# Cross attention and ternary FFN: load order, batch groups, statistics of x, and the layout of x and of the result

### What is the reference?

```python
x = x + xattn(layernorm(x), ctx, Wq, bq, Wk, bk, Wv, bv)   # 16 x 112 x 256, context 16 x 375 x 256
x = x + ffn(layernorm(x), weight, gamma, beta)

def xattn(xn, ctx, ...):
    q, k, v = xn @ Wq.T + bq, ctx @ Wk.T + bk, ctx @ Wv.T + bv
    return softmax(q @ k.T) @ v

def ffn(xn, weight, gamma, beta):
    y = xn * gamma + beta
    scale = max(abs(y)) / 127                 # one scale for all 16 batches
    yq = round(clip(y / scale, -127, 127)) * scale
    absw = abs(weight); mask = absw > 0.7 * mean(absw)
    alpha = sum(absw * mask) / max(sum(mask), 1)
    return yq @ (alpha * sign(weight) * mask).T
```

### Which lines change?

Loads are reordered on the queue. The groups of batches become 1, 1, 2, 4, 4, 4 (the first three in plain fp32), x comes in seven parts instead of five, and its normalising in units of 1, 1, 2, 2, ... batches. The weights `wqk` come in one load instead of two, with another order of columns. x is read from and the result written to the arguments' own layout (batch, row, column): each row of a batch is a piece of 1 KB, where before the batches of one part lay side by side. Statistics of x, normalising and transposing are put into other places of the engines' programs, the projection of the group of batch 1 is taken out of PSUM by VectorE, and the projections of the last two groups are done in one tick each.

```diff
-    GROUPS = [(0, 2), (2, 4), (4, 8), (8, 12), (12, 16)]
+    GROUPS = [(0, 1), (1, 2), (2, 4), (4, 8), (8, 12), (12, 16)]
-    PLAIN = 2
+    PLAIN = 3
-    X_PARTS = [(0, 2), (2, 4), (4, 8), (8, 12), (12, 16)]
+    X_PARTS = [(0, 1), (1, 2), (2, 4), (4, 6), (6, 8), (8, 12), (12, 16)]
+    X_UNITS = [(0, 1), (1, 2)] + [(b, b + 2) for b in range(2, B, 2)]
...
-        wqk_sb = sb("wqk_sb", [P, KD, 2 * D + 1])
+        wqk_sb = sb("wqk_sb", [P, 2 * W2 + KD])
...
-                sp.dma_start(x_sb[:, lo:hi, :].rearrange("p b d -> p (b d)"), xr[:, lo * D:hi * D]).then_inc(x_in[n], 16)
+                sp.dma_start(x_sb[:, lo:hi, :], x[lo:hi].rearrange("b s d -> s b d")).then_inc(x_in[n], 16)
...
             load_x(0)
-            load_wqk(0)
-            load_wqk(1)
+            sp.dma_start(wqk_sb[:, :], wqk).then_inc(wqk_in, 16)
+            load_x(1)
             load_ctx_t(0)
-            load_x(1)
+            load_x(2)
+            load_ctx(0)
             load_ctx_t(1)
-            load_ctx(0)
-            sp.dma_start(wv_sb[:, :], wv).then_inc(wv_in, 16)
+            sp.dma_start(wv_sb[:, :], wvf[:, 0:W2]).then_inc(wv_in, 16)
+            load_x(3)
+            load_ctx(1)
+            sp.dma_start(bv_all[:, :], bv.partition_broadcast(SQ)).then_inc(bv_in, 16)
             load_ctx_t(2)
-            sp.dma_start(bv_all[:, :], bv.partition_broadcast(SQ)).then_inc(bv_in, 16)
-            load_ctx(1)
-            load_x(2)
+            load_x(4)
+            load_ctx(2)
             load_ctx_t(3)
-            load_ctx(2)
+            load_ctx(3)
             load_ctx_t(4)
-            sp.dma_start(wf_sb[:, :], wf).then_inc(wf_in, 16)
-            load_ctx(3)
-            load_x(3)
+            sp.dma_start(wf_sb[:, :], wvf[:, W2:2 * W2 + 2 * KD]).then_inc(wf_in, 16)
+            load_x(5)
+            load_ctx(4)
             load_ctx_t(5)
-            load_x(4)
-            for b in range(4, B):
-                if b + 2 < B:
-                    load_ctx_t(b + 2)
+            load_ctx(5)
+            load_ctx_t(6)
+            load_x(6)
+            for b in range(6, B):
                 load_ctx(b)
+                if b + 1 < B:
+                    load_ctx_t(b + 1)
             for n, (lo, hi) in enumerate(PIECES):
                 sp.wait_ge(finished, n + 1)
-                sp.dma_start(out[:, lo * D:hi * D], out_sb[:, lo:hi, :].rearrange("p b d -> p (b d)")).then_inc(stored, 16)
+                sp.dma_start(out[lo:hi].rearrange("b s d -> s b d"), out_sb[:, lo:hi, :]).then_inc(stored, 16)
...
@@ TensorE @@
-            keep_warm(ps_z, 8)
+            keep_warm(ps_z, 9)
...
+            pe.wait_ge(wqk_in, 16)
+            for m in range(KD):
+                for k in range(KD):
+                    last = nc.tensor.matmul(ps_sc[m][:, 0:D], wq_sb[:, k, m * P:(m + 1) * P], wk_sb[:, k, :],
+                                            start=(k == 0), stop=(k == KD - 1))
+                last.then_inc(qk_in_psum, 1)
+                if m == 0:
+                    transpose_xn(0)
...
             project(0, 0)
             project(0, 1)
             scores(0)
-            scores(1)
             transpose_xn(1)
-
-            transpose_probs(0)
             project(1, 0)
             project(1, 1)
-            transpose_probs(1)
+            transpose_xn(2)
+
+            transpose_probs(0)
+            scores(1)
             context_of(0)
-
-            scores(2)
-            attend(0)
-            context_of(1)
-
-            scores(3)
-            transpose_xn(2)
-            transpose_probs(2)
-            attend(1)
-            transpose_xn(3)
-            transpose_z(0)
-            context_of(2)
             project(2, 0)
             project(2, 1)
 
+            transpose_probs(1)
+            attend(0)
+            scores(2)
+            context_of(1)
+
+            transpose_xn(3)
+            transpose_probs(2)
+            scores(3)
+            attend(1)
+            transpose_z(0)
+            transpose_xn(4)
+            context_of(2)
+
             transpose_probs(3)
             attend(2)
-            transpose_xn(4)
-            scores(4)
             transpose_z(1)
+            project(3, 0)
+            project(3, 1)
             context_of(3)
-            PROJECT_AT = {5: (3, 0), 6: (3, 1), 9: (4, 0), 10: (4, 1)}
-            XN_AT = {4: 5, 7: 6, 8: 7}
+            scores(4)
+            PROJECT_AT = {6: 4, 10: 5}
+            XN_AT = {4: 5, 5: 6, 8: 7, 9: 8}
...
@@ VectorE @@
+            def take_q(g, m):
+                lo, hi = GROUPS[g]
+                dve.wait_ge(qk_b_ready, 1)
+                dve.wait_ge(q_in_psum, KD * g + m + 1)
+                nc.vector.tensor_scalar(q_t[:, g % 2, m, 0:(hi - lo) * SQ], q_place(g, m), qk_b[:, m:m + 1], None, ALU.add)\
+                  .then_inc(q_ready[g], 1)
...
-            STATS_AT = {5: (12,), 6: (13,), 7: (14, 15)}
-            XN_AT = {4: 5, 7: 6, 8: 7}
+            STATS_AT = {4: (10, 11), 7: (12, 13), 8: (14, 15)}
+            XN_AT = {4: 5, 5: 6, 8: 7, 9: 8}
```

More of the change, by code:

```diff
@@ L20, with cross_attention_then_ternary_ffn @@
 ROUND = 1.5 * 2.0 ** 23 + 0x6600
-def cross_attention_then_ternary_ffn(nc, xr, ctx, ctx_t, wqk, wv, wf, bv, out):
-    SQ = xr.shape[0]
-    B, SK, D = ctx.shape
+def cross_attention_then_ternary_ffn(nc, x, ctx, ctx_t, wqk, wvf, bv, out):
+    B, SQ, D = x.shape
+    SK = ctx.shape[1]
     KD = D // P
@@ L54, in x_part, with x_unit @@
         return next(n for n, (lo, hi) in enumerate(X_PARTS) if lo <= b < hi)
+    def x_unit(b):
+        return next(n for n, (lo, hi) in enumerate(X_UNITS) if lo <= b < hi)
     with ExitStack() as stack:
@@ L64, in sem @@
             return stack.enter_context(nc.semaphore(name))
-        wqk_sb = sb("wqk_sb", [P, KD, 2 * D + 1])
+        wqk_sb = sb("wqk_sb", [P, 2 * W2 + KD])
+        wq_sb = wqk_sb[:, 0:W2].rearrange("p (k d) -> p k d", k=KD)
+        wk_sb = wqk_sb[:, W2:2 * W2].rearrange("p (k d) -> p k d", k=KD)
+        bq_sb = wqk_sb[:, 2 * W2:2 * W2 + KD]
         wv_sb = sb("wv_sb", [P, W2])
@@ L134, in cross_attention_then_ternary_ffn @@
         xn_t_f_ready, xn_t_hi_ready, xn_t_lo_ready = sem("xn_t_f_ready"), sem("xn_t_hi_ready"), sem("xn_t_lo_ready")
-        q_in_psum, q_ready = sem("q_in_psum"), sem("q_ready")
+        q_in_psum, q_ready = sem("q_in_psum"), [sem(f"q_ready{g}") for g in range(len(GROUPS))]
         scores_ready, neg_max_ready, probs_ready = sem("scores_ready"), sem("neg_max_ready"), sem("probs_ready")
@@ L157, in after_piece, with q_place @@
             return semaphores[name], by[name].index(n) + 1
-        def q_bank(g, m):
-            return (ps_q, {0: ps_o, 1: ps_z, 2: ps_xn}.get(g, ps_q))[m]
+        def q_place(g, m):
+            n = (GROUPS[g][1] - GROUPS[g][0]) * SQ
+            return (ps_q, {0: ps_o, 1: ps_z, 2: ps_xn, 3: ps_xn}.get(g, ps_q))[m][:, 0:n]
         def q_cols(b):
@@ L218, in _, with root_x @@
         def _(pool):
[L219 to L222, removed]
+            def root_x(u):
+                lo, hi = X_UNITS[u]
+                pool.wait_ge(ve1_ready, hi)
+                nc.gpsimd.tensor_tensor(rstd1[:, lo:hi], ve1[:, lo:hi], minus_half[:, 0:hi - lo], ALU.pow).then_inc(rstd1_ready, 1)
             def low_qk(k):
@@ L254, in _ @@
             root_x(1)
+            root_x(2)
             low_qk(0)
@@ L257, in _ @@
             add_bv(0)
-            root_x(2)
+            root_x(3)
             add_bv(1)
-            root_x(3)
             root_x1(0)
+            root_x(4)
             add_bv(2)
             root_x1(1)
-            root_x(4)
             add_bv(3)
-            ROOT_AT = {3: 5, 6: 6, 7: 7}
+            ROOT_AT = {4: 5, 5: 6, 8: 7, 9: 8}
             for t in range(3, B + 1):
-                root_x1(t - 1)
                 if t in ROOT_AT:
                     root_x(ROOT_AT[t])
+                root_x1(t - 1)
                 add_bv(t + 1)
@@ L279, in keep_warm, with transpose_xn @@
                     nc.tensor.matmul(bank[:, 0:P], ones[:, :], ones[:, :], start=True, stop=True)
[L281 to L287, removed]
+            def transpose_xn(u):
+                lo, hi = X_UNITS[u]
+                pe.wait_ge(xn_ready, hi)
+                at_least(pe, xn_t_f_ready, min(u, PLAIN))
+                at_least(pe, xn_t_lo_ready, u - PLAIN)
+                if u in (3, 5):
+                    pe.wait_ge(q_ready[2 if u == 3 else 3], KD)
                 for k in range(KD):
-                    for j in range(2):
-                        last = nc.tensor.transpose(ps_xn[:, (2 * k + j) * SQ:(2 * k + j + 1) * SQ],
-                                                   xn[:, (2 * p + j) % 4, k * P:(k + 1) * P], ident[0:SQ, 0:SQ])
+                    for b in range(lo, hi):
+                        at = (k * (hi - lo) + b - lo) * SQ
+                        last = nc.tensor.transpose(ps_xn[:, at:at + SQ], xn[:, b % 4, k * P:(k + 1) * P], ident[0:SQ, 0:SQ])
                 last.then_inc(xn_t_in_psum, 1)
@@ L296, in project @@
```

(133 more changed lines are left out.)

52 lines of the change are left out of this document (20 added, 32 removed).

### Where does the old version spend its time?

One profiled execution on the slowest core, in us unless ns is written; L12 is line 12 of the kernel. 1 busy time (PEld: TensorE's weight loads), 2 busy tenths in 40 slices (PEclk: granted clock), 3 DMA queues, 4 the chain that ended last, 5 costly groups with the idle time before them and its releaser, 6 DMA issues.

```text
span 110.8 us, 1942 instructions
## 1 busy us (share of the span) xinstructions
PE 96.7 (87%) x620; PEld 80.9 (73%) x620; DVE 73.5 (66%) x236; ACT 53.5 (48%) x129; POOL 28.8 (26%) x51
## 2 busy tenths in 40 slices
PE   6979999991797999999989899999999999958930
PEld 6767588850796678797968679798898898846820
DVE  0526523995941789647599983839686778868970
ACT  4013387242407187383837465664656642616900
POOL 3020500816150131404151540406324403210000
PEclk9999999999669999999999999999999999999999
DMA  3799999999999868455463737223140000000595
GB/s 81 230 294 238 273 253 240 265 244 249 222 231 252 203 184 264 135 154 145 132 161 127 214 99 231 52 92 96 45 145 0 0 0 3 0 6 0 184 295 183
DMA packets 7273, 17.24 MB, mean 156 GB/s; under 512 B 1024, under 2 KB 1360, under 8 KB 7264
## 3 DMA queue, kind: packets, MB, share of 16 engines
q1 hardware_dynamic: 7264, 17.13, 57.7%
HBM read 15.29 MB, written 1.84 MB: 155 GB/s over the span
## 4 chain that ended last, share of the span: by engine, by line
PE 48%; DVE 23%; DMA 10%; SPq 6%; issue 5%; ACT 3%; POOL 1%; DVEq 1%; ACTq 0%
PE ps_o L353 15%; PE ps_sc L329 10%; DMA x_sb<-xr 10%; PE ps_att L368 7%; PE ps_q L317 6%; DVE xn L647 4%; DVE x_sb L862 4%; PE ps_pt L339 3%; PE ps_xn L290 2%; DVE stats L635 2%; PE ps_z L386 2%; DVE x_sb L683 2%; DVE stats L686 2%; DVE neg_max L661 1%; SPq L181 1%
## 5 line engine op out<-in xcount | busy, mean ns | idle before, releaser
L353 PE MATMUL ps_o<-probs_t,ctx_sb 125*128 125x112 f32 x192 | 25.7, 286 | 0.0
L353 PEld LDWEIGHTS ps_o<-probs_t,ctx_sb 125*128 125x128 f32 x192 | 23.9, 200 | 0.2
L329 PE MATMUL ps_sc<-ctx_t_sb,q_t 128*112 128x375 f32 x64 | 22.9, 481 | 0.0
L242 POOL TENSOR_TENSOR rstd<-ve,minus_half 112x1 f32<-112x1 f32 x16 | 9.2, 575 | 45.5 <-DVE ve L694 45.5
L527 ACT ACTIVATE probs<-ps_sc,neg_max 112x375 f32<-112x375 f32 x16 | 9.2, 578 | 10.1 <-DVE neg_max L661 10.1
L329 PEld LDWEIGHTS ps_sc<-ctx_t_sb,q_t 128*112 128x112 f32 x64 | 10.1, 177 | 5.1 <-ACT q_t L520 0.4
L683 DVE SCALAR_TENSOR_TENSOR x_sb<-ps_att,inv_sum,x_sb 112x256 f32<-112x256 f32 x16 | 7.7, 479 | 8.9 <-PE ps_att L368 8.8
L236 POOL TENSOR_TENSOR x_sb<-x_sb,bv_all 112x256 f32<-112x256 f32 x16 | 12.1, 756 | 0.0
L549 ACT ACTIVATE z<-x_sb,shift,rstd 112x256 f32<-112x256 f32 x13 | 7.8, 603 | 8.2 <-DVE shift L701 8.1
L661 DVE TENSOR_REDUCE neg_max<-ps_sc 112x1 f32<-112x375 f32 x16 | 8.7, 543 | 2.7 <-PE ps_sc L329 2.7
L222 POOL TENSOR_TENSOR rstd<-ve,minus_half 112x2 f32<-112x2 f32 x8 | 5.6, 701 | 15.9 <-DVE ve L641 15.9
(11 more groups left out here) (132 smaller groups left out, 163.1 us busy)
## 6 DMA issues: line engine op xcount, KB each, us to landing
ctx_t_sb<-ctx_t SPq DMA_DIRECT2D x16, 375.0 KB, 7.3
ctx_sb<-ctx SPq DMA_DIRECT2D x16, 336.0 KB
out<-x_sb SPq DMA_DIRECT2D x7, 224.0 KB, 2.7
x_sb<-xr SPq DMA_DIRECT2D x3, 448.0 KB, 16.8
ctx_sb<-ctx SPq DMA_DIRECT2D x16, 39.0 KB
wqk_sb<-wqk SPq DMA_DIRECT2D x2, 256.5 KB, 4.7
x_sb<-xr SPq DMA_DIRECT2D x2, 224.0 KB, 4.9
wf_sb<-wf SPq DMA_DIRECT2D x1, 258.0 KB, 14.6
```

Source lines behind the costliest of these rows:

```text
L242: nc.gpsimd.tensor_tensor(rstd2[:, b:b + 1], ve2[:, b:b + 1], minus_half[:, 0:1], ALU.pow).then_inc(rstd2_ready, 1)
L329: last = nc.tensor.matmul(ps_sc[b % 2][0:SQ, 0:SK], q_t[:, g % 2, k, q_cols(b)], ctx_t_sb[:, b % RT, k * SK:(k + 1) * SK], start=(k == 0), ...
L353: last = nc.tensor.matmul(ps_o[:, m * SQ:(m + 1) * SQ], ctx_sb[:, b % RC, j * D + m * P:j * D + (m + 1) * P], probs_t[:, b % 2, j * SQ:(j ...
```

### How long did it take before?

| of the kernel before | |
|---|---|
| time, median of 3 runs | 113.48 us |
| the profiled execution: time, span in the trace | 112.81 us, 110.8 us |
| TensorE busy (matmul) | 96.7 us, 87% of the span |
| VectorE, ScalarE, GpSimd busy | 73.5, 53.5, 28.8 us |
| HBM read, written | 15.29 MB, 1.84 MB |
| chain that ended last: TensorE, VectorE, DMA | 48%, 23%, 10% |

### What was expected?

The prediction took TensorE to bound the kernel, busy 87% of the span. From 113.5 us it took 4.4 for removed waits and low clock and 0.5 at the start, and added 0.8: 109.4 us, range 106.8 to 112.8 us.

### What happened to the run time?

The edit cost 2.9% of the run time.

| | before | after |
|---|---|---|
| time, median | 113.61 us (112.06 to 114.03, 4 runs) | 116.13 us (115.25 to 116.94, 4 runs) |
| ratio, 95% interval | | 1.029 (1.021 to 1.036) |
| span of the profiled execution | 110.8 us | 114.4 us |
| to the start of the last `attend` | 94.30 us | 97.57 us |
| from there to the end | 16.50 us | 16.83 us |

A forecast was written before the change was run, and what follows sets the result against it.

The forecast's parts named there:

- the allowance of 0.5 us: In the reordered ticks of the engines' programs: new short waits would give back 0.5 us, an estimate.
- The gain: TensorE before 30 us: earlier x removes waits of 1.91 and 1.24 us and 1.27 us of low clock, 4.4 us.
- The start: First weights and projection: fewer bytes ahead and fewer columns, against a forfeited early pair of products (1.13 us); net -0.5 us.
- The stores: Tail: results stored in 1 KB instead of 2 KB pieces, so the last stores can queue; 0.3 us given back.
- The rival: First 30 us: smaller x pieces delay context, TensorE idles at lower clock; about 116 us; slower by over 2%: chance 0.08.

### Why was the prediction wrong?

Predicted were 109.4 us (106.8 to 112.8), measured 116.13 us. Two steps failed: a gain that was put down to the wrong cause, and an allowance that was far too small.

**The main cause of the loss** is the place of one ScalarE step. The change moved the first affine step (gamma and beta for the first pair of batches) from ScalarE's tick 3 to the end of its tick 4. TensorE cannot transpose the second pair of batches of the second layer norm before this step has emptied the PSUM bank. At its new place the step stands behind the exponentials of batch 5, which cannot start before 41.84 us, and behind a copy of transposed x. It ends at 44.03 us; TensorE had wanted the bank since 42.00 us. So TensorE waits 2.17 us and then runs the next products at the lower clock, 1.7 us more. In the kernel before the step was done 1.8 us before TensorE asked for it. Moved to a place where ScalarE stands idle, ahead of the exponentials of batch 4, it took the changed kernel from 116.13 to 111.81 us, below the 113.6 us of before. Moved to the new place in the kernel before, with nothing else changed, it took that kernel from 113.99 to 117.51 us, a ratio of 1.030 (1.021 to 1.040), where the whole change has 1.029. Whether the exponentials or the copy alone would have been enough for the wait was not tried.

**The step that failed on the sum** was the allowance of 0.5 us "for new short waits in the reordered ticks". The one wait above was worth 2.17 + 0.53 + 1.18 = 3.9 us. It could have been seen in the code: TensorE's tick 4 transposes x and then z, and ScalarE's tick 4 does the next batch's exponentials, copies the transposed x and only then does the affine step. The allowance was made without a walk through both programs.

**The gain was put down to the wrong cause.** The prediction said that late x held TensorE up by 1.91 and 1.24 us and cost it 1.27 us of low clock, 4.4 us in all, because the chain of waits passed through a load of 11.24 us. Loading x earlier and nothing else gave 113.44 us, a ratio of 1.003 (0.997 to 1.009), with waits of 1.59 and 1.23 us still there and the low clock behind them. And with nothing but the layout changed, and the loads in their old order, VectorE did not wait for that x at all in the trace, while TensorE's waits were 1.92 and 1.24 us. VectorE's own rows in the timeline of the kernel before say why:

```profile
18.02 0.69 DVE L763 TENSOR_TENSOR wv_lo<-wv_sb,wv_hi 128x512 fp32r<-128x512 f32 x1 [3.51 <-ACT wv_hi L583]
19.13 0.43 DVE L635 BATCH_NORM_STATS2 stats<-x_sb 112x6 f32<-112x256 f32 x1 [0.42 <-DMA x_sb<-xr]
...
26.19 0.21 DVE L701 TENSOR_SCALAR shift<-mv,rstd 112x1 f32<-112x1 f32 x1 [1.26 <-POOL rstd L242]
26.32 0.38 DVE L674 TENSOR_TENSOR o_lo<-ps_o,o_hi 128x224 fp32r<-128x224 f32 x1
...
27.72 0.62 DVE L654 TENSOR_TENSOR xn_t_lo<-ps_xn,xn_t_hi 128x448 fp32r<-128x448 f32 x1
```

VectorE waited 0.42 us for x. For 3.51 us before that it stood at the low part of the value weights, which is ahead of the statistics in its program. And the low half of the attended rows (`o_lo`), for which TensorE waited 1.91 us, stood behind a small `shift` of the second norm that waited 1.26 us for a root from GpSimd. The wait of 1.24 us is the same delay passed on: from `o_lo` VectorE goes on without a pause to `xn_t_lo`, the low half of the transposed x, at 27.72 us. GpSimd took the root second, behind the root of batches 6 and 7, whose statistics VectorE had only just made. Its rows in the timeline of the kernel before:

```profile
24.94 0.70 POOL L222 TENSOR_TENSOR rstd<-ve,minus_half 112x2 f32<-112x2 f32 x1 [2.46 <-DVE ve L641]
25.61 0.55 POOL L242 TENSOR_TENSOR rstd<-ve,minus_half 112x1 f32<-112x1 f32 x1
```

The Trainium skill ("TensorE: Matmul & The Clock Gate", Architectural detail: the array is 16× 32×32, not 1× 128×128) says that ScalarE and VectorE take their instructions strictly first in, first out. The trace agrees: `o_lo` starts at 26.32 us, right behind the `shift` (26.19 us) that it does not need.

**The gain then did not come, for a new reason.** The change did remove the two old waits, but it normalises batches 6 and 7 on VectorE behind the residual of batch 1, while TensorE wants their transpose right after the product on which that residual waits. So TensorE idles 2.14 us in the same place, and the context product behind it takes 2.77 us again: of the 4.4 us forecast, 1.0 us came. With the normalising put ahead of the residual, the idle time fell to 0.75 us and the product to 1.50 us. With this and the affine step both moved, the kernel took 110.22 us, 1.6 us less than with the affine step alone, and 0.974 of before (0.965 to 0.983). So this kernel, with two steps in other places, does reach the range predicted (106.8 to 112.8 us); the program that was given does not, and the earlier x, which was to bring the gain, is not shown to bring any.

**The start** was put at -0.5 us: fewer bytes ahead of the first weights (112 KB by the page, not 113) and a smaller first projection, against one pair of products that can no longer run early. In the profiled executions TensorE had the same instructions behind it (projections of batches 0 to 3, scores and transposed probabilities of 0 and 1, context of 0) at 18.61 us, 18.15 us before: 0.5 us later, not earlier. Four traces with the old start of TensorE's program have 17.5 to 18.2 us here and four with the new one 17.6 to 18.7 us, so neither a gain nor a loss is clear of the scatter. The smaller first projection brought the first scores forward, from 11.10 to 9.47 us. New waits, 0.53 us for the transposed x of batch 1 in all four traces and 0.55 us for the probabilities of batch 0 in two of them, and the second group's own projections took it back.

**The stores**, in pieces of 1 KB instead of 2 KB, were put at +0.3 us, and the tail grew by 0.33 us (16.83 against 16.50 us). This term was right, or a little small (and the stores are issued by SyncE, not by VectorE, whose results they wait for): in the other traces the tail took 16.7 and 16.8 us with the old layout and 17.0 to 17.5 us with the new one.

**The terms together**, as the two traces have them: 1.0 us gained where 4.4 were forecast, 0.5 us lost at the start where 0.5 were to be gained, 3.9 us of new waiting and low clock where 0.5 were allowed, and 0.3 us in the tail. That makes 3.7 us more, and the spans differ by 3.6 us.

**The rival** named for a slower end, smaller pieces of x that make the context late, had the right time, 116 us, for the wrong reason. The layout alone took the kernel before to 114.4 us, a ratio of 1.011 (0.996 to 1.027). In the changed kernel TensorE waited for a load only at the start, 0.54 us for the first weights, and VectorE waited for x only before 10 us.

What is left open: how much of the 2.6% that both moves together gave comes from the load order, from the groups of one batch, or from the new order of the ticks; this was not tried.

### What carries over to other kernels?

When work is moved between ticks of in-order programs, walk through each pair of engines with the new order: for every instruction that TensorE will wait for, see what stands ahead of it on its own engine and when the last of that can start. Here the affine step had its input at about 34 us, but stood behind exponentials that could not start before 41.84 us, in the very tick in which TensorE asks for its result; one tick earlier it had 1.8 us to spare. Before a late load is blamed, look at the idle time of the engine that reads it: a long DMA piece on the chain of waits says when the data came, not how long anybody waited for it. The Trainium skill ("Perfetto Trace Analysis", Optimization Strategy) advises the same for the engine that is to become faster, to take its gaps and to find what releases each; here VectorE's gap of 0.42 us at the load stands right behind the one of 3.51 us.

### What did the runs show of the hardware?

One wait of TensorE cost nearly twice its length: 2.17 us of idling, and 1.7 us behind it. From about 45 to 48.6 us the granted clock was at its lower level, 1.2 GHz (0.50 of full speed), and the two products there took 2.03 and 2.61 us instead of 1.50 and 1.43 us. Low clock was seen behind all five idle times of 2.14 to 2.17 us in these traces, in four kernels. With both moves made, the idle times in those places were 0.76 us at most, and every slice of the span had a granted clock of 0.9 or more. Two things keep this from being a fixed price. Behind the two waits of 1.9 and 1.2 us that the kernel before has, the low clock ended earlier in its own trace than in those with the layout or the affine step alone changed: the same products took 6.0 us there, and 7.3 and 7.0 us in the others. And one execution of the changed kernel with the affine step moved, 111.98 us, of which there is no trace, shows a mean granted clock of 1.00, though the program still has the order that made TensorE idle 2.15 us in the one traced.
